# Attention on the first chunk's keys, late norms by Newton steps, three late splits behind the routing's tokens

**Profiler page.** The page is one execution under the profiler, slowest core; times in us unless marked ns, Lnnn a source line. Parts: engine busy times, 40 slices in busy tenths (PEclk is TensorE's granted clock), DMA queues, the critical chain, the costliest instruction groups (busy, mean ns, idle before and its releaser), DMA issues.

```text
span 474.0 us, 11635 instructions
## 1 busy us (share of the span) xinstructions
PE 429.8 (91%) x4478; PEld 243.5 (51%) x4480; DVE 289.5 (61%) x795; ACT 369.3 (78%) x503; POOL 169.2 (36%) x166
## 2 busy tenths in 40 slices
PE   6996989999899999999999989999998779889893
PEld 6885233433454645546455434444344567776573
DVE  5799988814335334343252222367768999969946
ACT  2866999996788797887978989999993577778221
POOL 4059200030230320303200016777720677605771
PEclk9798799999999999999999989999999999999988
DMA  6302032179478788797880534222210366732122
GB/s 164 90 2 46 1 46 46 29 160 366 149 209 289 252 279 242 205 309 235 284 235 32 194 113 133 52 73 70 55 47 1 107 172 180 142 54 63 51 73 77
DMA packets 61424, 63.15 MB, mean 133 GB/s; under 512 B 16109, under 2 KB 42250, under 8 KB 61370
## 3 DMA queue, kind: packets, MB, share of 16 engines
q1 hardware_dynamic: 56644, 53.36, 36.7%
q0 software_dynamic: 4320, 8.86, 9.1%
q10 hardware_dynamic: 406, 0.20, 0.1%
HBM read 52.74 MB, written 7.01 MB: 126 GB/s over the span
## 4 chain that ended last, share of the span: by engine, by line
PE 41%; ACT 21%; DVE 19%; issue 10%; DMA 6%; POOL 3%; POOLq 0%; DVEq 0%; ACTq 0%
PE bank L1646 14%; ACT region_b L695 13%; PE scores L1632 6%; DMA region_b<-xn_rows,slot_token 4%; PE scores L1704 4%; PE scores L1692 3%; ACT xn L701 3%; PE bank L1714 2%; POOL region_b L538 2%; ACT L695 2%; PE bank L2009 2%; ACT L701 2%; PE bank L1669 2%; DVE region_a L1332 1%; PE scores L1999 1%
## 5 line engine op out<-in xcount | busy, mean ns | idle before, releaser
L695 ACT ACTIVATE region_b<-scores 128x1024 f32<-128x1024 f32 x256 | 241.2, 1053 | 35.1 <-PE scores L1632 34.2
L1646 PE MATMUL bank<-region_b 128*16 128x256 f32 x2048 | 138.6, 387 | 2.1 <-DVE av_out L990 1.9
L519 POOL DMA_INDIRECT region_a<-xn_rows,slot_token x32 | 32.5, 1014 | 154.7 <-DVE h_rows L1088 103.6
L1632 PE MATMUL scores<-region_b 32*128 32x512 f16 x512 | 71.8, 392 | 10.0 <-ACT region_b L695 6.9
L1646 PEld LDWEIGHTS bank<-region_b 128*16 128x16 f32 x2048 | 46.9, 96 | 58.7 <-issue 32.4
L1632 PEld LDWEIGHTS scores<-region_b 32*128 32x128 f16 x512 | 18.7, 91 | 69.7 <-ACT region_b L695 44.6
L538 POOL DMA_INDIRECT region_b<-xn_rows,slot_token x31 | 35.0, 1128 | 30.1 <-DVE slot_token L1281 21.0
L1088 DVE COPY h_rows<-scores 128x512 f32<-128x512 f32 x32 | 22.1, 692 | 24.7 <-PE scores L1692 24.7
L1104 DVE TENSOR_TENSOR slots_io<-bank,region_a 128x512 f32<-128x512 f32 x8 | 5.5, 692 | 51.1 <-PE bank L1714 51.1
L1692 PE MATMUL scores<-region_a,slots_io 128*64 128x512 f32 x128 | 32.8, 610 | 0.2
L1714 PE MATMUL bank<-region_a,xn 128*64 128x128 f32 x512 | 32.4, 280 | 0.4 <-issue 0.4
(11 more groups left out here) (315 smaller groups left out, 680.1 us busy)
## 6 DMA issues: line engine op xcount, KB each, us to landing
region_a<-in_L_ffn_w SPq DMA_DIRECT2D x64, 512.0 KB, 6.0
region_b<-in_L_ffn_W SPq DMA_DIRECT2D x31, 128.0 KB, 2.3
region_a<-in_L_ffn_b SPq DMA_DIRECT2D x17, 128.0 KB, 2.7
slot_out<-slots_io SPq DMA_DIRECT2D x8, 256.0 KB, 8.2
y_out<-region_b SPq DMA_DIRECT2D x7, 256.0 KB, 2.7
region_a<-in_L_attn_x SPq DMA_DIRECT2D x4, 256.0 KB, 4.4
xn_rows<-xn SPq DMA_DIRECT2D x1, 1024.0 KB, 5.1
region_a<-in_L_ffn_W SPq DMA_DIRECT2D x1, 1024.0 KB, 6.0
```

The costliest lines, as they stand in the source:

```text
L519: g.indirect_dma_start(ring_in[m % RING], None, xn_rows, bass.IndirectOffsetOnAxis(IDX[:, m:m + 1], 0), bounds_check=T - 1, oob_is_err=Tru ...
L695: a.activation(PR[:, n % PBUF, 2 * h:2 * h + 2, :], S[:, 2 * pair:2 * pair + 2, :], ACT.Exp, scale=SCALE).then_inc(s["exp_done"], 1)
L1632: last = mm(S[:, 2 * PAIR_OF[half] + j % 2], KT[head, hg, keys], QT[head, hg, BLK * c:BLK * c + BLK], start=True, stop=True)
L1646: last = mm(AV[32 * j:32 * j + VW, cols], VA[:, tile, HG * (g % NHG) + j, :], PR[:, st % PBUF, j, cols], start=(st == 0 and half == 0), st ...
```

**Old kernel.**

| | before |
|---|---|
| median of 3 runs | 475.45 us (473.43 to 475.89) |
| the profiled execution, its own time | 475.74 us |
| its span in the trace | 474.0 us |
| TensorE busy | 429.8 us, 91% |
| ScalarE busy | 369.3 us, 78% |
| VectorE busy | 289.5 us, 61% |
| GpSimd busy | 169.2 us, 36% |
| chain that ended last | TensorE 41%, ScalarE 21%, VectorE 19%, issue 10%, DMA 6%, GpSimd 3% |
| one late split on VectorE (L981, L983, L984) | 0.69, 0.69 and 1.23 us |
| late norms on VectorE (L971, L972) | 0.28 and 1.75 us |
| copy of one finished group (L990) | 0.69 us |

**Computes.**

```python
xn = layernorm(x)
# attention: 16 heads of 8, inputs h = layernorm(xn) * ln_w + ln_b
q, k, v = heads(h @ qkv_w.T + qkv_b)
q = q / maximum(norm(q), 1e-12)
k = k / maximum(norm(k), 1e-12)
a = softmax(q @ k.T * sqrt(8)) @ v
attn = xn + a @ out_w.T + out_b
# experts: 64, the best 3 of each row, at most 64 rows for one expert
top_l, top_i = top_k(xn @ gate_w + gate_b, 3)
pos = place of the row among those of its expert     # cumulative sum of one-hots
y = gelu(buf @ w1 + b1) @ w2 + b2                    # buf: rows gathered by expert
x = x + attn + sum of the three rows of y, weighted
# then layernorm, an RWKV mixer and 8 experts (best 2) as the second layer
```

**Change tried.** The second chunk's keys are now turned by SyncE in place of TensorE and a copy of VectorE; the tiles begin when the first chunk's keys and queries are there, and tile 4 waits for the second chunk's keys. The second chunk's high part of the queries goes from ScalarE to GpSimd, and the splits' buffers move out of the exponentials' region. The late norms' root (ScalarE) and reciprocal (VectorE) become Newton steps on VectorE at tile 9. Of the four late splits, which were at tiles 7, 8, 18 and 18, one is now at tile 18 and three are behind `slot_tokens`, at tiles 24, 24 and 25. The first group's eviction goes into the routing, and the output bias is added by GpSimd behind the first four gathers.

```diff
+        KSs, QSs = [KS, late_k[1]], [QS, late_q[1]]
@@ SyncE
-            sp.wait_ge(s["hi_q"], EARLY)
+            sp.wait_ge(s["hi_k"], EARLY)
+            sp.wait_ge(s["lo_k"], EARLY)
+            turn_by_dma(KT[:, :, BLK:2 * BLK], KSs[1], "keys_turned")
             sp.wait_ge(s["lo_q"], EARLY)
             turn_by_dma(QT[:, :, BLK:2 * BLK], QSs[1], "queries_turned")
...
             sp.wait_ge(s["inverted"], 1)
-            sp.wait_ge(s["base_done"], 2 * NC)
+            sp.wait_ge(s["base_done"], NC)
@@ GpSimd
+                    late_squares(NC - 1)
+                    pool.wait_ge(s["qn_ready"], c + 1)
+                    link(g.tensor_copy(qs[:, :, 0:2, :], twice))
...
             for m in range(NPAIR):
+                if m == RING:
+                    add_output_bias()
@@ ScalarE
             norms(1)
+            a.activation(LEAD[:], EPS[:], ACT.Exp)
...
             high_keys(1)
+            queries_cols()
...
-            high_queries(1)
-            queries_cols()
-            act.wait_ge(s["late_sq"], NC - EARLY)
-            a.activation(NL[:], NL[:], ACT.Sqrt).then_inc(s["late_std"], 1)
@@ VectorE
             projected(3)
+            keys_cols(0)
+            low_keys(1)
             late_sums(2)
-            low_keys(1)
-            keys_cols(0)
             late_sums(3)
-            keys_cols(1)
+            def newton(dst, x, y, step):
+
+                link(v.tensor_scalar(y.bitcast(U32), x.bitcast(U32), 1, None, ALU.logical_shift_right))
+                link(v.tensor_scalar(y.bitcast(I32), y.bitcast(I32), -1.0, 1597463007.0, ALU.mult, ALU.add))
+                for i in range(3):
+                    link(v.scalar_tensor_tensor(step, y, -0.5, y, ALU.mult, ALU.mult))
+                    link(v.tensor_tensor(step, step, x, ALU.mult))
+                    last = v.scalar_tensor_tensor(y if i < 2 else dst, step, 1.5, y, ALU.add, ALU.mult)
...
             def late_split(c, si):
...
+                if c == NC - 1:
+                    dve.wait_ge(s["keys_turned" if si else "queries_turned"], 16 * CH)
...
-            dve.wait_ge(s["kt_sb"], EARLY)
+            dve.wait_ge(s["kt_sb"], 1)
             dve.wait_ge(s["qt_sb"], 1)
...
             link(v.tensor_tensor(MH[:], MH[:], EQ[:, 2], ALU.add))
+            evacuate(0)
...
-            late_lengths()
             for n in range(TILES):
...
-                if n == 7:
-                    late_split(2, 1)
-                if n == 8:
-                    late_split(2, 0)
                 if n in TOKENS:
                     divide(TOKENS[n] - 1)
+                if n == 9:
+                    late_lengths()
...
                 if n == 18:
-                    late_split(3, 1)
-                    late_split(3, 0)
+                    late_split(2, 1)
                 if n == 23:
                     slot_tokens()
+                if n == 24:
+                    late_split(2, 0)
+                    late_split(3, 1)
+                if n == 25:
+                    late_split(3, 0)
@@ TensorE
             warm(6, 10)
-            pe.wait_ge(s["hi_k"], 2)
-            pe.wait_ge(s["lo_k"], 2)
-            pe.wait_ge(s["kt_sb"], 1)
-            turn_halves(KSs[1], 0, "kt_ps")
-            warm(6, 16)
...
+                if half == 2 * CH:
+                    pe.wait_ge(s["keys_turned"], 16 * CH)
...
-            pe.wait_ge(s["kt_sb"], EARLY)
+            pe.wait_ge(s["kt_sb"], 1)
             pe.wait_ge(s["qt_sb"], 1)
```

More of the change, by code:

```diff
@@ L174, in build @@
         TMPs = [TMP, carve(RB, 16384, 1024)]
-        KSs = [KS, carve(RB, 17408, 1024, F16).rearrange("p (n w d) -> p n w d", w=4, d=HD)]
-        QSs = [QS, carve(RB, 18432, 1024, F16).rearrange("p (n w d) -> p n w d", w=4, d=HD)]
         WL1 = carve(RB, 19456, 512).rearrange("p (j n) -> p j n", n=P)
@@ L310, in build @@
             var_ready std_ready xn_ready hvar_ready hstd_ready hscale_ready hn_ready w1_in wt_ps wt_sb xnt_ps xnt_sb hnt_ps ht_sb qkv_ps qkv_sb v_ps v_sb lg_ps lg_sb
-            sq_ready nq_ready ns_ready inv_ready kn_ready qn_ready hi_k hi_q lo_k lo_q kt_ps qt_ps kt_sb qt_sb late_in late_sq late_std late_split queries_turned late_turned
+            sq_ready nq_ready ns_ready inv_ready kn_ready qn_ready hi_k hi_q lo_k lo_q kt_ps qt_ps kt_sb qt_sb late_in late_sq late_scale late_split keys_turned queries_turned late_turned
             qk_ready exp_done av_done a_evac ep_ps ep_used top_ready gexp_ready mask_ready count_ready count_used slots_ready
@@ L493, in _ @@
                 g.tensor_tensor(qa, qa, NS[:, 0:64].unsqueeze(2).to_broadcast([P, CH * HEADS, HD]), ALU.mult).then_inc(s["qn_ready"], 1)
-                if c == EARLY - 1:
+                qs = QSs[c % 2]
+                twice = qa.unsqueeze(2).to_broadcast([P, CH * HEADS, 2, HD])
+                if c == 0:
+                    pool.wait_ge(s["hi_q"], 1)
+                else:
                     late_squares(NC - 1)
-                pool.wait_ge(s["hi_q"], c + 1)
-                qs = QSs[c % 2]
-                g.tensor_tensor(qs[:, :, 2:4, :], qa.unsqueeze(2).to_broadcast([P, CH * HEADS, 2, HD]), qs[:, :, 0:2, :],
+                    pool.wait_ge(s["qn_ready"], c + 1)
+                    link(g.tensor_copy(qs[:, :, 0:2, :], twice))
+                g.tensor_tensor(qs[:, :, 2:4, :], twice, qs[:, :, 0:2, :],
                                 ALU.subtract).then_inc(s["lo_q"], 1)
@@ L506, in _ @@
                 g.tensor_tensor(BASE[:, rows, :], X[:, rows, :], XN[:, rows, :], ALU.add).then_inc(s["base_done"], 1)
[L507 to L511, removed]
             pool.wait_ge(s["xn_out"], 16)
@@ L515, in _, with add_output_bias @@
             pool.wait_ge(s["late_split"], 2 * (NC - EARLY))
+            def add_output_bias():
+                for c in range(NC):
+                    rows = slice(CH * c, CH * c + CH)
+                    pool.wait_ge(s["base_done"], NC)
+                    g.tensor_tensor(BASE[:, rows, :], BASE[:, rows, :], out_b[:].unsqueeze(1).to_broadcast([P, CH, D]), ALU.add
+                                    ).then_inc(s["base_done"], 1)
             for m in range(NPAIR):
+                if m == RING:
+                    add_output_bias()
                 if m >= RING and m % RING == 0:
@@ L676, in _ @@
                 a.activation(dst, ps[bank][:, 0:n], ACT.Copy).then_inc(s["wt_sb"], 1)
-            high_queries(1)
-            queries_cols()
-            act.wait_ge(s["late_sq"], NC - EARLY)
-            a.activation(NL[:], NL[:], ACT.Sqrt).then_inc(s["late_std"], 1)
-            act.wait_ge(s["wt_sb"], 4)
-            a.activation(WDEC[:], DECAY, ACT.Exp).then_inc(s["decay_exp"], 1)
             def exps(n, between=None):
@@ L689, in exps @@
                     act.wait_ge(s["qk_ready"], 2 * n + (h + 1))
-                    if n == PBUF - 1 and h == 0:
-                        act.wait_ge(s["queries_turned"], QUERIES_TURNED)
+                    if n == 2 and h == 0:
+                        act.wait_ge(s["late_sq"], NC - EARLY)
                     if n >= PBUF and h == 0:
@@ L824, in _ @@
                 exps(n, DOWN.get(n - 1))
+                if n == 0:
+                    act.wait_ge(s["wt_sb"], 4)
+                    a.activation(WDEC[:], DECAY, ACT.Exp).then_inc(s["decay_exp"], 1)
                 if n == 6:
@@ L962, in _ @@
             projected(3)
+            keys_cols(0)
+            low_keys(1)
             late_sums(2)
-            low_keys(1)
-            keys_cols(0)
             late_sums(3)
-            keys_cols(1)
-            def late_lengths():
-                dve.wait_ge(s["late_std"], 1)
-                link(v.tensor_scalar(NL[:], NL[:], NORM_EPS, None, ALU.max))
-                link(v.reciprocal(NL[:], NL[:]))
+            def newton(dst, x, y, step):
[5 more added lines that the diff above has]
+                    last = v.scalar_tensor_tensor(y if i < 2 else dst, step, 1.5, y, ALU.add, ALU.mult)
+                    if i < 2:
+                        link(last)
+                return last
+            def late_lengths():
+                dve.wait_ge(s["late_sq"], NC - EARLY)
+                flat = NL[:].rearrange("p c n -> p (c n)")
+                sums, roots, steps = (TMP[:, 256 * i:256 * i + 256] for i in range(3))
+                link(v.tensor_scalar(sums, flat, NORM_EPS * NORM_EPS, None, ALU.max))
+                newton(flat, sums, roots, steps).then_inc(s["late_scale"], 1)
+                dve.wait_ge(s["late_scale"], 1)
             def late_split(c, si):
                 n = CH * HEADS
+                if c == NC - 1:
+                    dve.wait_ge(s["keys_turned" if si else "queries_turned"], 16 * CH)
                 parts = {1: (late_k[c - EARLY], slice(0, 4, 2), slice(1, 4, 2)), 0: (late_q[c - EARLY], slice(0, 2), slice(2, 4))}
@@ L1036, in positions @@
                 dve.wait_ge(s["count_ready"], h + 1)
-                dve.wait_ge(s["base_done"], 2 * NC)
                 rows = slice(NT // 2 * h, NT // 2 * (h + 1))
```

(11 more changed lines are left out.)

**Outcome.** The edit cost 2.9% of the run time.

| | before | after |
|---|---|---|
| median | 475.37 us (4 runs, 473.43 to 475.89) | 489.04 us (4 runs, 488.28 to 489.43) |
| ratio | | 1.029, 95% interval 1.0262 to 1.0319 |
| profiled execution, its own time | 475.74 us | 489.43 us |
| its span | 474.0 us | 487.4 us |
| ScalarE's first exponential | 44.76 us | 38.76 us |

The kernel is 13.7 us slower. 12.3 of them are there when TensorE turns the shifts. The tiles did start 6.0 us earlier, as these rows of ScalarE's timeline after the change show (they answer to the earlier trace rows). Their counts also tell where the lead goes: 14 exponentials (L700) lie before the row at 53.67 and 34 before the row at 78.14.

The account below looks back on a forecast made before the run. The later of ScalarE-paced attention tiles and the VectorE-SyncE string sets the expert rounds' start. The roughly 6 us gained is given back and about as much again lost by the later load, taken as 5.5 us: 481 us, between 476.5 and 486.

Parts of the forecast that it names:

- The tiles start 6.3 us earlier: ScalarE's first exponential, no longer behind the second chunk's keys, was to start at 38.4 instead of 44.8, 6.3 us earlier.
- The turning is serial: SyncE's queue: four transposes take 5.1 to 6.1 us, the next follow without a gap, the shifts' load only behind them.
- The third group is evicted at about 90: VectorE's eviction ahead of the first late block: 94.6 before, about 90 with the earlier start less some VectorE waits.
- The load goes out some 7 us later, taken as 5.5 us of loss: SyncE's shifts' load: three blocks turned from about 93 to 109.5, some 7 us later; 5.5 us of loss taken.
- The time follows the load: TensorE stands in front of the shifts; the later string sets when expert rounds begin, and the rest follows.
- The strongest way to the other side: SyncE's three blocks overlap, load out near 100, early start survives, 470 us; faster overall had a chance of 0.11.

**Why the forecast had the direction right and the size wrong.**

The forecast was 481 us, 5.5 us slower; the kernel took 489.04, which is 13.7 us slower, and outside the range of 476.5 to 486.

The main cause is the order of the late splits and their turning on SyncE. Three of the four blocks (one block is one split's four transposing transfers) now come behind the third group's eviction. They are turned one after the other, about 5.3 us each, and the load of the experts' shifts and the first weights stand behind them. The load went out at 114.94 instead of 102.08, 12.9 us later, and TensorE waited 11.2 us in front of it. With the norms and splits at their old places, and the first group's eviction back among the tiles, the kernel took 476.84 us; with that eviction alone moved back, 486.04. So 9.2 us hang on where norms and splits stand and about 3 on the eviction inside the routing. The 9.2 us did not come by an earlier third group: with all of these at their old places it was evicted at 95.74, as late as after the change (95.60), and the load still went out at 103.22.

Two things are in the late load, the place of the splits and the queue. VectorE makes the three splits one after another, and the last ends at 104.75; it ended at 93.25 before. Had its block then found the queue free, the load would by an estimate from these rows (104.75 and 5.3) have gone out near 110. So about 8 of the 12.9 us are in the late place of the last split alone, and about 5 in the two blocks ahead of its own.

Point by point:

- **The tiles start 6.3 us earlier.** Held: 38.76 instead of 44.76, 6.0 us. But 1.5 us of that was gone by the 15th exponential: TensorE waited 1.35 us at tile 4 for the second chunk's turned keys, and its granted clock was 0.50 (1.2 GHz) from 42 to 50. The forecast had neither in its sum.
- **The turning is serial.** Held: from 98.9, where the split behind the eviction ends, to 114.84 SyncE's queue turns three blocks in 15.9 us. One block more made the load go out 3.9 us later (5.1, counted from the third group's eviction) and the kernel 4.1 us slower. The Trainium skill, in "DMA: Bandwidth & Descriptors" (Latency and other measured facts), puts transposing transfers at 261 GB/s where the middle dimension isn't contiguous; an estimate by it is 0.5 us for one 128 KB transfer and 6 us for the three blocks. This trace differs, at 1.27 us of the queue for one, about 103 GB/s, and the measurement decides.
- **The third group is evicted at about 90** (94.6 less the 6.3 of the earlier start, plus some waits on VectorE). This is the step that failed. It came at 95.6, 5.6 us later than I had taken it and 1.0 us later than before, so no lead was left at that point. My figure left 1.7 us for the waits on VectorE. The trace has 7.67 us of VectorE standing still inside the routing for the first group, then 5.1 us of Newton norms (2.1 us with the reciprocal before) right ahead of the places for which TensorE's counts wait. ScalarE gave the lead back in waits of 2.15 and 3.22 us. Moving the eviction out of the routing won 2.8 us at the third group and 3.0 us at the end.
- **The load goes out some 7 us later, taken as 5.5 us of loss.** I shaded the sum down, in case the third group ended sooner. It ended later, and the shading made the miss 1.9 us larger (109.5 less 102.1 is 7.4). With the third group late the load came 5.4 us later than forecast (114.9 against 109.5); that, the shading and the addition of the next point are nearly all of the 8.2 us by which the forecast fell short.
- **The time follows the load.** Held, with a small addition of 0.8 us: the load was 12.9 us late and the kernel 13.7 us slower. After 11.2 us with next to no matmul the granted clock was 0.50, 1.2 GHz, until past 122, where four score matmuls took 0.61 us instead of 0.39. The last copy of the first round's rows was 14.3 us late (129.99 against 115.66), and the second round's slots 13.5 (139.22 against 125.77).
- **The strongest way to the other side, overlapping turning and 470 us,** didn't come about: in SyncE's queue one block followed the other in every run. Its price was off too. It had the load near 100, but overlapping would not have helped the splits, of which the last ended 9.2 us behind the start of the third group's eviction (104.75 against 95.60). Nor was it only the loads' place in the line: with the shifts' load and two weight loads ahead of the last three blocks' turning the kernel still took 486.40 us, as TensorE waited for the first gather until 113.5 and VectorE's first copy of the slots for the last turned block until 116.8.

What stays open: norms and splits were moved back together, so their shares of the 9.2 us are not told apart by a run, though the third group's time, as said, speaks for the splits. How the 12.9 us divide between the late splits and the queue is an estimate that no run tested. Whether a transfer's 1.27 us is SyncE's issue or the transfer itself was not tried. The 1.9 us by which the kernel with splits, norms and eviction moved back is still above the kernel before was not followed up; its load goes out 1.1 us later.

**What to carry to other kernels.**

An earlier start of one engine is worth only what the next meeting point with the slower string leaves of it; follow that string to the meeting point before booking the gain. Work that is moved to a later, quieter place on its own engine still has consumers: price the queue behind it (here SyncE's turning, in order, with other loads behind) and not only the engine's idle time. A wait put into the middle of an engine's list delays all that stands behind it: here a copy-out inside the routing stood 7.67 us for its values, and put behind the routing it still stood 3.38, but the kernel was 3.0 us faster. Turning on a second queue is no free way out: the Trainium skill, in "DMA: Bandwidth & Descriptors" (Silent corruption: two transposing streams in flight at once), wants the later stream's first transpose to wait until the earlier stream is done; no run here shows it.

**What the runs showed of the hardware.**

A transposing transfer of 128 KB between places in SBUF held SyncE's queue for a median of 1.27 us in every run (single ones up to 2.45), also where none stood right behind it, and landed a median of 2.5 us after its issue. The first plain loads of 512 KB behind it went out every 0.5 us (four in 2.11 us). I had not expected the plain loads to be so much cheaper to send than the smaller transposing ones.

TensorE's clock was low for some of this early part in both kernels, which the forecast didn't have: a mean of 0.68 granted from 46 to 50 and 0.50 from 50 to 54 before, and 0.50 (1.2 GHz, the lower of its two levels) from 42 to 50 after, where 16 value matmuls took 1.84 us instead of 0.99. Ahead of that TensorE had been busy for 2.1 of the 4 us from 38 to 42 after, and before for 2.1 from 38 to 42 and 3.1 from 42 to 46.
